# Attention row maxima in two parts and two halves of heads, each half sent by its own DMA

### What does this kernel compute?

```python
# x: 16 batches x 256 tokens x 128 channels; 16 heads of 8
x = x + 0.5 * ffn(layernorm(x))      # ffn: fp4 block quantised x, h and weights; silu(gate) * up; down
x = x + attn(layernorm(x))           # below
x = x + 0.5 * ffn(layernorm(x))

def attn(X):
    A = einsum('bhqd,bhkd->bhqk', Q, K) / sqrt(8)      # causal mask, then softmax over k
    A = softmax(where(causal, A, -inf))
    return einsum('bhqk,bhkd->bhqd', A, V) @ Wo + bo
```

### What does the change do?

The heads are cut into halves of eight, and the S blocks are reordered so that the first six cover the first half. Each half has its own split (`ns0`, `ns1`), transpose and copy (`nm0`, `nm1`), DMA and semaphore. The split is one subtraction: the upper 16 bits of the float32 maximum are the first bf16 part, the rest is the second, and the third part is dropped, so `nmT` has 16 rows a half where it had 48. ST0 waits for the first half, ST6 for the second. In the bank at1 the order of use becomes nm1, v, xT, nm0, qk; the values step moves from lag 2 to lag 3, `nm0` runs at lag 4, and qk, its copy and its split come later in the turn.

```diff
+S_BLOCKS = [block for g in range(GROUPS) for block in ((0, HG * g, HG), (1, HG * g, 2), (1, HG * g + 2, 2))]
+NM_PARTS = 2
+SROWS = QROWS + NM_PARTS
...
-    "third stack v",
-    "",
-    "S0 S1 S2 S3 S4 S5 S6 S7 S8 S9 S10 S11",
-    "nmS nm ST0 ST1 ST2 ST3 ST4",
+    "third stack",
+    "v",
+    "S0 S1 S2 S3 S4 S5 S6 S7 S8 S9 S10 S11 ns0 nm0",
+    "ns1 nm1 ST0 ST1 ST2 ST3 ST4",
...
-nmS ST5 S0 oT0 third  ST6 n0 S1  ST7 nm lnN S2 stack  ST8 S3 oT1 n1 AV0 AV1 bias
-ST9 oc0 xT S4  ST10 xTc lnS S5 yT  yTc ST11 lnA S6  ST0 lnE S7 wo qk c1
-ST1 wa S8  ST2 split S9 AV2 AV3  ST3 c2 oc1 sS S10 v  ST4 sA S11 sE
+ns1 ST5 S0 oT0 third  ST6 n0 S1  ST7 nm1 lnN S2 stack  ST8 S3 v oT1 n1 AV0 AV1 bias
+ST9 oc0 xT S4  ST10 xTc lnS S5 yT  yTc ns0 ST11 lnA S6  ST0 lnE S7 wo
+ST1 wa S8 nm0  ST2 S9 qk c1 AV2 AV3  ST3 oc1 sS S10 split  ST4 c2 sA S11 sE
...
+                    wait_apart(sp, taken["nm"], HALVES * b + half + 1, passed_sp)
+                    if not first(b, 1):
+                        wait_apart(sp, nm_loaded[half], 16 * b, passed_sp)
+                    sp.dma_start(q_stack[QROWS:SROWS, s, heads, :], nmT[:, half, s, :]).then_inc(nm_loaded[half], 16)
...
-                nc.vector.tensor_copy(nm_parts[:, :, 0, :], nm[:, :, :]).then_inc(nm_step, 1)
-                dve.wait_ge(nm_step, 4 * b + 1)
-                nc.vector.tensor_tensor(nm_rest[:, :, :], nm[:, :, :], nm_parts[:, :, 0, :], ALU.subtract).then_inc(nm_step, 1)
-                dve.wait_ge(nm_step, 4 * b + 2)
-                nc.vector.tensor_copy(nm_parts[:, :, 1, :], nm_rest[:, :, :]).then_inc(nm_step, 1)
-                dve.wait_ge(nm_step, 4 * b + 3)
-                nc.vector.tensor_tensor(nm_parts[:, :, 2, :], nm_rest[:, :, :], nm_parts[:, :, 1, :], ALU.subtract).then_inc(nm_step, 1)
+                    dve.wait_ge(taken["S"], CHUNKS * b + CHUNKS // HALVES * (half + 1))
+                    upper = nm_upper(s, half)
+                    nc.vector.tensor_tensor(upper[:, :, HH:], nm[:, s % NM_BUFFERS, half, :, 0:HH], upper[:, :, 0:HH], ALU.subtract).then_inc(nm_step, 1)
...
-                    if c == 0:
-                        pe.wait_ge(nm_loaded, 16 * (b + 1))
+                    if c % (CHUNKS // HALVES) == 0:
+                        pe.wait_ge(nm_loaded[c // (CHUNKS // HALVES)], 16 * (b + 1))
```

More of the change, by code:

```diff
@@ L23 @@
 CHUNKS = 3 * GROUPS
+HALVES = 2
+HH = H // HALVES
+S_BLOCKS = [block for g in range(GROUPS) for block in ((0, HG * g, HG), (1, HG * g, 2), (1, HG * g + 2, 2))]
 PARTS = 3
 QROWS = PARTS * PARTS * D
-SROWS = QROWS + PARTS
+NM_PARTS = 2
+SROWS = QROWS + NM_PARTS
 MASK_RUN = 5
@@ L97 @@
 NM_TURNS = ATT_UNROLL - 1
+NM_BUFFERS = 2
+FIRST_SCORES_AT = 4
 FFN1_END = 13
@@ L105 @@
 WARM = """
-f.hT0 f.xT lnN f.hT1 f.xq f.gu0 xT xTc f.lnV f.gu1 qk c1 third f.hq f.h0 f.h1 lnS lnA split lnE f.xr f.lnS f.dn0 f.hr f.lnN f.dn1 v c2 stack
+f.hT0 f.xT lnN f.hT1 f.xq f.gu0 v xT xTc f.lnV f.gu1 qk c1 third f.hq f.h0 f.h1 lnS lnA split lnE f.xr f.lnS f.dn0 f.hr f.lnN f.dn1 c2 stack
 """
 FIRST_SCORES = """
-third f.hT0 f.xT lnN f.hT1 f.xq f.gu0 xT xTc f.gu1 qk c1 f.dn0 f.dn1 f.hq f.h0 f.h1 split f.hr f.xr v c2 stack
+third f.hT0 f.xT lnN f.hT1 f.xq f.gu0 v xT xTc f.gu1 qk c1 f.dn0 f.dn1 f.hq f.h0 f.h1 split f.hr f.xr c2 stack
 """
@@ L112 @@
 REST_TRANSPOSES = "f.hT0 f.hT1 f.dn0 f.dn1"
-REST_SCORES = "S0 S1 S2 lnS S3 f.hT0 S4 lnA S5 f.hT1 S6 lnE S7 f.dn0 S8 f.dn1 S9 S10 S11"
+REST_SCORES = "S0 S1 S2 lnS S3 f.hT0 S4 lnA S5 f.hT1 S6 lnE S7 f.dn0 S8 ns0 f.dn1 S9 S10 nm0 S11"
 FULL = " ".join(ATT_ORDER)
@@ L117 @@
               (None, 3, "bias"), (None, 4, "bias"), (None, 5, FULL), (None, 6, FULL), (None, 7, FULL)]
-LAST_PROBS = "nmS ST5 oT0 n0  ST6 nm f.xq  ST7 oT1  ST8  ST9 n1  ST10  ST11 AV0 yT f.xr"
+LAST_PROBS = "ns1 ST5 oT0 n0  ST6 nm1 f.xq  ST7 oT1  ST8  ST9 n1  ST10  ST11 AV0 yT f.xr"
 LAST_RESIDUAL = "f.lnN f.xa  ST0  ST1 AV1 oc0 yTc  ST2 AV2  ST3  ST4 AV3 wo f.xq oc1 wa sS sA sE"
@@ L136 @@
 assert sorted(FFN_ORDER) == sorted(FFN_LAG) and sorted(FFN2_ORDER) == sorted(FFN2_LAG) and sorted(ATT_ORDER) == sorted(ATT_LAG)
-ATT_BANK = {"oT0": "at0", "oT1": "at0", "yT": "at0", "wo": "at0", "nm": "at1", "xT": "at1", "qk": "at1", "v": "at1"}
+ATT_BANK = {"oT0": "at0", "oT1": "at0", "yT": "at0", "wo": "at0", "nm0": "at1", "nm1": "at1", "xT": "at1", "qk": "at1", "v": "at1"}
 ATT_BANK.update({f"S{c}": f"s{c % 3}" for c in range(CHUNKS)})
@@ L142 @@
 AV_BANK = "ot0"
-SERIES = {k: (k, 0, 1) for k in ("xT", "qk", "v", "nm", "yT", "wo")}
+SERIES = {k: (k, 0, 1) for k in ("xT", "qk", "v", "yT", "wo")}
+SERIES.update({f"nm{n}": ("nm", n, HALVES) for n in range(HALVES)})
 SERIES.update({f"oT{j}": ("oT", j, NT) for j in range(NT)})
@@ L169, in bank_user_before, with place @@
     for back in range(it + 1):
-        for s in (earlier if back == 0 else users[::-1]):
-            if 0 <= it - back - ATT_LAG[s] < batches:
+        for s in sorted(users, key=lambda s: -place(s, it - back)):
+            if (back or place(s, it) < place(step, it)) and 0 <= it - back - ATT_LAG[s] < batches:
                 return s, it - back - ATT_LAG[s]
     return None
+def place(step, it):
+    return len(ATT_ORDER) if step == "nm0" and it == FIRST_SCORES_AT else ATT_ORDER.index(step)
 def first(b, n):
@@ L309, in macaron_kernel @@
         mask_q, mask_k = sb("mask_q", [MASK_ROWS, T], BF16), sb("mask_k", [MASK_ROWS, T], BF16)
-        ones = sb("ones", [PARTS, T], BF16)
+        ones = sb("ones", [NM_PARTS, T], BF16)
         half_power = sb("half_power", [P, NT])
@@ L376, in macaron_kernel @@
         v_stack = sb("v_stack", [P, ATT_UNROLL, NT, H * VW])
[L377 to L380, removed]
+        nm = sb("nm", [P, NM_BUFFERS, HALVES, NT, NM_PARTS * HH])
+        nmT = sb("nmT", [NM_PARTS * HH, HALVES, ATT_UNROLL, T], BF16)
         row_inv = sb("row_inv", [P, NT, H])
@@ L383, in macaron_kernel, with nm_upper @@
         yT = sb("yT", [P, T])
+        def nm_upper(s, half):
+            return nm[:, s % NM_BUFFERS, half].bitcast(BF16).rearrange("p j (w two) -> p j w two", two=2)[:, :, :, 1]
         def v_slots(s, n):
@@ L435, in macaron_kernel @@
         parts_stored, stacks_loaded, bias_added = sem("parts_stored"), sem("stacks_loaded"), sem("bias_added")
-        nm_step, nm_loaded, masked, inv_ready = sem("nm_step"), sem("nm_loaded"), sem("masked"), sem("inv_ready")
+        nm_step, masked, inv_ready = sem("nm_step"), sem("masked"), sem("inv_ready")
+        nm_loaded = [sem(f"nm{n}_loaded") for n in range(HALVES)]
         stored = sem("stored")
@@ L481, in _ @@
             sp.dma_start(k_stack[QROWS:SROWS, :, :, :].rearrange("p s h t -> p (s h) t"),
-                         ones[:, :].unsqueeze(1).to_broadcast([PARTS, ATT_UNROLL * H, T])).then_inc(ones_stacked, 16)
+                         ones[:, :].unsqueeze(1).to_broadcast([NM_PARTS, ATT_UNROLL * H, T])).then_inc(ones_stacked, 16)
             for stack, rows, ready, steps in ((q_stack, mask_q, mask_q_ready, MASK_RUN + 1), (k_stack, mask_k, mask_k_ready, MASK_RUN + 2)):
@@ L505, in stack, with load_nm, f @@
                 sp.dma_start(q_stack[QROWS:SROWS, s].rearrange("p h t -> p (h t)").rearrange("p (n w) -> p n w", w=width),
[L506 to L515, removed]
+                             zeros_bf[0:NM_PARTS].rearrange("p h k -> p (h k)").unsqueeze(1)
+                             .to_broadcast([NM_PARTS, H * T // width, width])).then_inc(stacks_loaded, 16)
+            def load_nm(half):
+                heads = slice(HH * half, HH * half + HH)
+                def f(b, s, it):
+                    wait_apart(sp, taken["nm"], HALVES * b + half + 1, passed_sp)
+                    if not first(b, 1):
+                        wait_apart(sp, nm_loaded[half], 16 * b, passed_sp)
+                    sp.dma_start(q_stack[QROWS:SROWS, s, heads, :], nmT[:, half, s, :]).then_inc(nm_loaded[half], 16)
+                return f
+            sp_steps = {"stack": stack}
+            sp_steps.update({f"nm{n}": load_nm(n) for n in range(HALVES)})
+            att = Pipeline(ATT_ORDER, ATT_LAG, ATT_UNROLL, NB, sp_steps)
             att.peeled(range(att.start))
@@ L794, in v_copy, with nm_copy, f @@
                                ps[:, 0:T].rearrange("p (j h d) -> p j h d", j=NT, d=D)).then_inc(done, 1)
[L796 to L800, removed]
+            def nm_copy(half):
+                def f(b, s, it):
+                    ps, done = wait_filled(f"nm{half}", b)
+                    if not first(b, NM_TURNS):
+                        act.wait_ge(nm_loaded[half], 16 * (b - NM_TURNS + 1))
+                    nc.scalar.copy(nmT[:, half, s, :], ps[0:NM_PARTS * HH, 0:P].bitcast(BF16)).then_inc(done, 1)
+                return f
             def exp(c):
@@ L844, in _ @@
             nc.scalar.mul(wdT[0:KLAST, KT - 1, :], banks[7][0:KLAST, (KT - 1) * C:KT * C], 0.5).then_inc(wT_read, 1)
-            steps = {"lnN": a_norm, "xTc": a_x_copy, "c1": first_parts, "c2": second_parts, "v": v_copy, "nm": nm_copy, "yTc": y_copy}
```

(40 more changed lines are left out.)

### What does the profiler show before the change?

How to read it: one execution, slowest core, us unless ns; L and a number is a source line. 1 busy time by engine, 2 the same in 40 slices (tenths; PEclk the granted TensorE clock), 3 DMA queues, 4 the chain that set the end, 5 groups by cost and what they waited for, 6 DMA issues and landing times.

```text
span 474.9 us, 12583 instructions
## 1 busy us (share of the span) xinstructions
PE 398.1 (84%) x3510; PEld 287.8 (61%) x3518; DVE 417.4 (88%) x1132; ACT 318.4 (67%) x861; POOL 261.4 (55%) x494
## 2 busy tenths in 40 slices
PE   1769888988977999899889988889998768888886
PEld 0336566756764677676667666666554456656665
DVE  4999999999889989989888988888757999999994
ACT  4677888887634777777767777766762466666743
POOL 6565666564425767767667776655750443333331
PEclk9998999999999999999999999999799999999999
DMA  7887000002554554455444455540000000000001
GB/s 218 242 132 134 5 0 0 2 0 82 141 138 127 150 150 130 126 150 145 125 122 130 131 134 149 129 126 4 3 1 2 1 24 12 22 22 22 22 16 40
DMA packets 38441, 39.32 MB, mean 83 GB/s; under 512 B 1789, under 2 KB 35453, under 8 KB 36093
## 3 DMA queue, kind: packets, MB, share of 16 engines
q1 hardware_dynamic: 38397, 38.79, 31.3%
HBM read 21.91 MB, written 10.49 MB: 68 GB/s over the span
## 4 chain that ended last, share of the span: by engine, by line
PE 29%; issue 24%; DVE 19%; ACT 11%; DMA 10%; POOL 5%; ACTq 1%; POOLq 0%; DVEq 0%; SPq 0%
DMA q_stack<-nmT 10%; PE bank L1349 5%; PE bank L1376 5%; ACT probs L811 4%; PE bank L1316 3%; PE bank L1293 2%; PE bank L1380 2%; PE bank L1203 2%; DVE f_h L1042 2%; ACT hq_magic L688 2%; POOL hq_out L564 2%; DVE hq_normed L899 2%; PE bank L1154 2%; PE bank L1406 2%; PE bank L1204 2%
## 5 line engine op out<-in xcount | busy, mean ns | idle before, releaser
L1086 DVE TENSOR_REDUCE nm<-bank 128x2 f32<-128x512 f32 (+1 forms) x192 | 126.6, 682 | 21.2 <-PE bank L1316 18.7
L811 ACT ACTIVATE probs<-bank 128x512 f32<-128x512 f32 x192 | 109.4, 607 | 41.7 <-PE bank L1349 40.9
L640 POOL TENSOR_SCALAR_AFFINE_SELECT probs<-probs 128x256 f32<-128x256 f32 (+1 forms) x192 | 90.5, 485 | 62.3 <-ACT probs L811 59.9
L1349 PE MATMUL bank<-q_stack,k_stack 75*128 75x256 bf16 (+1 forms) x512 | 74.6, 250 | 16.3 <-DMA q_stack<-nmT 9.6
L1316 PE MATMUL bank<-k_stack,q_stack 127*128 127x256 bf16 (+1 forms) x512 | 73.2, 246 | 1.5 <-DVE nm L1086 1.5
L1349 PEld LDWEIGHTS bank<-q_stack,k_stack 75*128 75x128 bf16 x512 | 37.6, 98 | 35.8 <-ACT probs L811 14.7
L1203 PE MATMUL bank<-wguT,f_xT 128*128 128x352 f32 x128 | 52.4, 492 | 6.2 <-ACT f_xT L734 4.0
L1234 PE MATMUL bank<-wdT,f_hT 128*128 128x128 f32 (+1 forms) x384 | 53.4, 275 | 1.4 <-ACT f_hT L752 1.4
L1234 PEld LDWEIGHTS bank<-wdT,f_hT 128*128 128x128 f32 (+1 forms) x384 | 49.9, 192 | 6.5 <-issue 0.9
L741 ACT ACTIVATE f_silu<-bank 128x352 f32<-128x352 f32 x64 | 29.2, 456 | 30.6 <-PE bank L1204 30.4
L1204 PE MATMUL bank<-wguT,f_xT 128*128 128x352 f32 x128 | 48.7, 463 | 0.0
(11 more groups left out here) (152 smaller groups left out, 925.4 us busy)
## 6 DMA issues: line engine op xcount, KB each, us to landing
q_stack<-q_parts SPq DMA_DIRECT2D x16, 576.0 KB
k_stack<-k_parts SPq DMA_DIRECT2D x16, 576.0 KB
q_parts<-qk_parts SPq DMA_DIRECT2D x16, 192.0 KB, 2.1
k_parts<-qk_parts SPq DMA_DIRECT2D x16, 192.0 KB, 2.4
v_stack<-zeros_bf SPq DMA_DIRECT2D x1, 2048.0 KB, 10.5
k_parts<-qk_parts SPq DMA_DIRECT2D x16, 128.0 KB, 2.3
out_dram<-x_all SPq DMA_DIRECT2D x15, 128.0 KB, 1.8
q_stack<-mask_q SPq DMA_DIRECT2D x1, 1664.0 KB
```

The costliest lines, as they stand in the source:

```text
L640: nc.gpsimd.affine_select(out=v, in_=v, compare_op=ALU.is_ge, fill=0.0, base=0, pattern=[[0, heads], [1, P]], channel_multiplier=-1).then_ ...
L811: nc.scalar.activation(probs[:, c, :], ps[:, :], ACT.Exp, scale=SCALE).then_inc(done, 1)
L1086: nc.vector.tensor_reduce(nm[:, j, h0:h0 + n], ps[:, :].rearrange("p (h k) -> p h k", h=n), AX_X, ALU.max, negate=True).then_inc(done, 1)
L1349: last = nc.tensor.matmul(ps[:, w * n:w * n + w], k_stack[0:SROWS, s, HG * g + h, k0:k0 + P], q_stack[0:SROWS, s, HG * g + h, q0:T], start ...
```

### How fast was the old version?

| what | before |
|---|---|
| time, median of 3 runs | 478.17 us (473.1 to 479.55) |
| the profiled execution, span | 474.9 us |
| TensorE matmul busy | 398.1 us, 84% |
| VectorE busy | 417.4 us, 88% |
| ScalarE busy | 318.4 us, 67% |
| GpSimd busy | 261.4 us, 55% |
| `DMA q_stack<-nmT` in the chain that ended last | 10% of the span |

### What was expected?

It took a chain returning each turn through the maxima's split, transpose, copy and DMA as the bound, neither TensorE nor VectorE being full. From 478 us, about 7 us plus 2 us gained made 469 us, range 461 to 479.

### Did it help?

Change in run time: +0.84%.

The changed kernel takes 481.34 us (479.80 to 483.54, 20 runs) against 477.61 us (473.10 to 481.09, 20 runs): a ratio of 1.0084, interval 1.0064 to 1.0104. It is slower by 0.8%. The profiled executions spanned 480.1 us against 474.9 us, both at a mean granted TensorE clock of 0.989. That clock differs from run to run, and the time with it. Of the 26 runs of the kernel before that were taken beside the first four experiments, the six at 0.996 took 472.9 to 475.5 us; the changed kernel's three runs at 0.996 took 479.8 to 480.2 us. At one and the same clock the change costs 4 to 7 us, more than the 3.7 us between the medians.

A forecast was written before the change was run, and what follows sets the result against it.

The forecast's parts named there:

- The wait for the DMA of the maxima, 8.9 us, and for the split, 1.4 us, goes away.: In 158 us of full attention turns, TensorE's waits of 10.3 us together; DMAs under 5 us should be hidden for both halves.
- Of 10.3 us of waits about 7 are kept, and 2 us more outside, so 478 less 9.: The sum: about 7 us gained in full attention turns, 2 us in turns around them, giving 469 us.
- TensorE gets two more transposes of 0.22 us.: In each attention turn, TensorE was to gain two added transposes of 0.22 us.
- 2 us more from the turns around the full ones.: Three turns ahead of the full attention stretch and the thinner turns behind were to gain 2 us by the same wait.
- VectorE's four small operations become two, 0.82 to about 0.4 us a turn.: Splitting the row maxima in attention: two subtractions replace four VectorE operations, 0.82 us becoming about 0.4 us a turn.
- The copy on ScalarE has room.: The added copy in attention costs ScalarE some 0.35 us a turn; it was busy 115.5 us of 158 us.
- The way to the other side, a series of users of one bank, 484 us.: In attention, queries and keys, split, first half's copy and exps run in series: 1 us a turn over 15 turns, 484 us.
- The named pair: Two users of the shared bank come closer: queries and keys must wait for the first half's copy to free it.
- a turn as about 13.0 us: Length of an attention turn, given beside the work of two turns from 281.20 to 307.40 us.

The follow-up runs named there:

- the first four experiments: Changed kernel with old order (472.77 us), only queries and keys back (473.76 us), only values back (480.63 us); kernel before with new order alone (480.79 us).

### Why was the prediction wrong?

The main cause: a turn of attention has a stretch that TensorE sets (from the block ST7 to the next batch's ST3, 10.49 us with 0.02 us idle after the change) and a stretch that ScalarE sets (ST3 to ST7), and the new order put TensorE work into the first. It is shown by putting the queries and keys (with their copy and split) back and the first half's transposes out of that stretch: 473.76 us in place of 481.34. That TensorE's work there is what counts is shown by computing one block of scores three times over, 0.44 us of TensorE work a turn: between ST7 and ST3 the kernel took 489.24 us, between ST3 and ST7 it took 481.64 us.

- *The wait for the DMA of the maxima, 8.9 us, and for the split, 1.4 us, goes away.* Right: neither has a row among TensorE's waits after the change, between 182 and 340 us. The halves by themselves do not cost: with the halves and the old order the kernel took 472.77 us, 0.8% under the kernel before, though its full turn was as long as before (13.28 against 13.27 us), as TensorE now waited 9.6 us for ScalarE to copy the values out of the shared bank. With the halves and only the values moved it took 473.76 us and a full turn 13.02 us.
- *Of 10.3 us of waits about 7 are kept, and 2 us more outside, so 478 less 9.* This is the step that failed. The waits did go: all of TensorE's between 182 and 340 us fell from 15.9 to 7.7 us. But it was a sum of gains only: it took the wait out of the stretch between ST7 and ST3 (idle 0.96 us a turn before, 0.02 us after) and priced no work put into it. In that stretch the values cost 0.60 us; they had stood between ST3 and ST7. The first half's transposes cost 0.31 us there, and the queries and keys 0.24 us more than at their old place, though they stood in the stretch already. That makes 1.15 us. The halves with the old order had 9.34 us of work there and the kernel before 9.19 us, another 0.15 us. These parts make 1.30 us; by the totals the work rose by 1.28 us (9.19 to 10.47 us) and the idle time fell by 0.94 us, so the stretch grew by 0.34 us a turn (10.15 to 10.49 us). The 0.15 us come from the product with `yT` (the other steps differ by hundredths): from S7 ahead of it to the step behind it took 0.67 us a turn before and 0.85 us with the halves in either order. In these turns the delay was absent when TensorE had idled just ahead and present when it had not; the last section shows it.
- *TensorE gets two more transposes of 0.22 us.* The size was near, but it was told and then left out of the sum, and so was the move of the values, which was not told at all. The price of a step is not its duration but what its place costs: 0.44 us of repeated matmuls a turn was free behind ST3 and cost 7.9 us in all between ST7 and ST3.
- *2 us more from the turns around the full ones.* Wrong in sign at the start, right in part at the end. By the start of each batch's first exp, the first came 1.8 us later (153.8 against 152.0 us), the next three intervals were 2.8 us longer in sum, and nine full turns 3.5 us longer; the last three intervals were 2.1 us shorter, the exps of the last batch 1.4 us shorter, and what follows 0.6 us longer. The sum is 5.2 us, by which the spans differ. Of the 3.5 us gained at the end, 1.1 us lie in two intervals at full clock. The rest is not shown to be the change's: there the kernel before had 7 us at the lower clock, 1.2 GHz of 2.4 GHz (0.51 in the row's last figure but two), and the changed kernel none. In the 4 us ahead of it TensorE was busy for 3.01 us:

```profile
339.00:346.00 7.00, 7.00 (x66) 3.60 (x64) 4.58 (x15) 4.52 (x10) 4.61 (x10) 0.51 0.01 4
```

- *VectorE's four small operations become two, 0.82 to about 0.4 us a turn.* Right (24 of 0.20 us in some 12 turns), and of no use: VectorE then waited 27.7 us for score blocks where it had waited 15.0 us.
- *The copy on ScalarE has room.* Right: the copies, 0.35 us each, stand behind the exps of ST1 and ST7, outside of ScalarE's own stretch, which takes 3.14 us against 3.12 us before.
- *The way to the other side, a series of users of one bank, 484 us.* The named pair was close: the queries behind the first half's copy is the place that cost. The mechanism was not: TensorE shows no idle time ahead of the queries. It lost by work in its own stretch, and that 484 us came near the measured 481.34 us is luck. True waits at that bank came only in two of the experiments: with the first half's transposes right behind the values TensorE waited 9.6 us, with the values right behind the split of the queries 11.8 us.

Moving the values and the queries without the halves made the kernel before take 480.79 us. In its full turns the move was nearly free, 13.28 against 13.27 us in the mean of five and 1.0 us over nine, as the wait for the DMA took most of it in. The profile is 5.9 us longer: 3.1 us ahead of the nine full turns and 1.8 us behind them, where its clock stood at the lower level for 14 us, against 7 us in the kernel before. Once the halves had removed that wait, nothing was left to take the move in.

A small thing beside: the forecast took a turn as about 13.0 us. Its two windows give 13.1 us, and five turns give 13.27 us.

Open: what the values cost by themselves in the whole. Beside the queries at their old place the values' move is worth 1.0 us (472.77 against 473.76 us), which the two spreads cannot tell from none, since each kernel traded a stall at the bank for work in TensorE's stretch. The first exp came later in all traces with the values moved (153.0 to 155.2 us, against 151.3 to 152.4 us in the three others), and this was not tested. Part of it may be the clock: the changed kernel (153.8 us) was at the lower clock from 115.8 to 119.4 us, and the same kernel with the added matmuls between ST3 and ST7, which was not, came to 153.0 us.

### What carries over to other kernels?

When an edit hides the last wait of an engine in some stretch of the turn, every step that the same edit moves into that stretch is paid in full, as here. Before such an edit, cut the turn where the limiting engine changes, and sum work and waits of each stretch apart: a step is free in one and costs its whole length in the other. An old wait can also be what made an order cheap.

### What did the hardware show unexpectedly?

TensorE can lose time between two blocks without waiting for anything that the trace shows, and an idle moment just ahead can hide the loss. The float32 product with `yT` stands behind the same two bf16 matmuls of 256 columns in both kernels. First the kernel before, then the changed one:

```profile
254.99 0.39 PE L1349 MATMUL bank<-q_stack,k_stack 75*128 75x256 bf16 x2 [0.80 <-DMA q_stack<-nmT]
255.22 0.38 PE L1316 MATMUL bank<-k_stack,q_stack 127*128 127x256 bf16 x2
255.44 0.61 PE L1406 MATMUL bank<-wqkvo,yT 128*128 128x128 f32 x4
255.88 1.03 PE L1293 MATMUL bank<-a_xT,wqk 128*128 128x256 f32 x4
...
260.86 0.38 PE L1336 MATMUL bank<-k_stack,q_stack 126*128 126x256 bf16 x2
261.19 0.68 PE L1428 MATMUL bank<-wqkvo,yT 128*128 128x128 f32 x4
261.71 0.38 PE L1371 MATMUL bank<-q_stack,k_stack 74*128 74x256 bf16 x2
```

From the start of the block ahead of the product (S7) to the step behind the product it takes 0.66 us in the first and 0.85 us in the second. In the first the product's first weight load starts 0.001 us after the start of the last matmul ahead of it, in the second 0.18 us after. The kernel before with the new order has both in one trace: in the five turns in which TensorE had waited 0.3 to 1.1 us four matmuls earlier, the load starts 0.002 us after that matmul, and in the next four, without such a wait, 0.18 to 0.26 us after. In the thinner turns behind these it starts on time without such a wait, so the wait is one thing that hides the loss and not the only one. Still a part of a wait that is taken away can come back as work.

The queries and keys show the same: 1.06 us to the next step behind the short bf16 matmuls of S9, with the load 0.19 us late, and 0.86 us behind the float32 product with `yT`, with the load 0.002 us after the matmul. Short matmuls ahead are not the reason by themselves: in the kernel before with the new order the values stand behind the same four short matmuls, 0.055 us apart, and in its full turns their load comes at most 0.04 us late and they take 0.50 to 0.54 us; in the changed kernel it comes 0.16 to 0.23 us late, and they take 0.54 to 0.55 us.

The Trainium skill, "TensorE: Matmul & The Clock Gate", section "Step-by-step: what each phase is for", says that the next tile's weights load while the current matmul runs. This trace agrees where the load starts 0.001 to 0.003 us after the start of the matmul ahead, and differs at the places where it starts 0.16 to 0.26 us after it. Register and semaphore instructions of TensorE's queue stand around these places, but whether they cause the gap was not tested.
